# Setup order at the head of a four-layer kernel: POOL's memsets after DVE's setup, two waits moved, two ACT tables loaded beforehand

## The diff under test

POOL waits for `s_set` = "win", the last step of DVE's setup, before its first memset. PE's strand L no longer waits for "cst" at its start; instead it waits for "l0" (the scaled weights) in element 0's first layers, where these are read. ACT asks for the table LE at the start of strand L, and for EO in element 0's `att0` before the wait for the product "uzg".

```diff
@@ tensor_engine: ffn0
                 hc, hp = hA[:, PAD:], hA[:, PAD - 1:PAD - 1 + T]
+                if j.b == 0:
+                    eng.wait_ge(s_set, SET["l0"])
                 eng.wait_ge(*j.dve("h"))
                 mm(PL, wk1, hc, stop=False)
@@ tensor_engine: strand_l
                 eng.wait_ge(s_w[0], 16)
-                eng.wait_ge(s_set, SET["cst"])
                 for (b, n), j in jl.items():
@@ scalar_engine: att0
                 u, z, g, a = (tL[0:32, i, :] for i in (1, 2, 3, 0))
+                if j.b == 0:
+                    use(EO)
                 eng.wait_ge(*j.pe("uzg"))
@@ scalar_engine: strand_l
             def strand_l():
+                use(LE)
                 eng.wait_ge(s_set, SET["eps"])
@@ pool_engine
+            eng.wait_ge(s_set, SET["win"])
             eng.memset(Qs[:, :, :], 0.0).then_inc(s_setg, 1)
```

## The program it belongs to

```
# x_prev: x one step back in time; LN: layer norm
k   = relu(xk @ W_k.T) ** 2            # xk = mu_k * h + (1 - mu_k) * h_prev, h = LN(x)
x   = x + sigmoid(xr @ W_r.T) * (k @ W_v.T)
...
u, z, g = split(rmsnorm(LN(x)) @ W_in + b_in)
ut, dt  = tanh(u @ W_x + b_x), sigmoid(z @ W_dt + b_dt)
h_t     = (1 - dt_t) * h_(t-1) + dt_t * ut_t
```

## Baseline

| what | before |
|---|---|
| median of 3 runs (lowest, highest) | 2948.31 us (2947.48, 2950.14) |
| the profiled execution's own time; its span | 2950.97 us; 2949.2 us |
| PE, DVE, ACT, POOL busy | 83%, 81%, 58%, 56% |
| table loads at L1374 | 165 of 1283 ns |
| chain that ended last | DVE 30%, PE 26%, ACT 14%, issue 14%, POOL 10% |

### Its profile

How to read it: one execution, slowest core, us unless ns; L and a number is a source line. 1 busy time by engine, 2 the same in 40 slices (tenths; PEclk the granted TensorE clock), 3 DMA queues, 4 the chain that set the end, 5 groups by cost and what they waited for, 6 DMA issues and landing times.

```text
span 2949.2 us, 30410 instructions
## 1 busy us (share of the span) xinstructions
PE 2451.3 (83%) x8616; PEld 879.6 (30%) x8616; DVE 2374.8 (81%) x3435; ACT 1712.2 (58%) x2864; POOL 1657.1 (56%) x1305
## 2 busy tenths in 40 slices
PE   5667776878879987898879988997879898988897
PEld 1222322323332332223322323233322333333222
DVE  3488899888899989999898999989899987256261
ACT  3557545763847666484848576584728372633443
POOL 3377485683835768486837686586837681121102
PEclk8898877789989989998989989998899999999898
DMA  2133232132322324132312332232323331121101
GB/s 92 44 104 107 79 124 87 56 100 92 101 79 75 103 81 130 67 122 76 125 53 96 96 112 97 73 123 83 125 63 113 98 112 34 55 73 58 42 21 65
DMA packets 160408, 253.40 MB, mean 86 GB/s; under 512 B 20208, under 2 KB 58224, under 8 KB 159984
## 3 DMA queue, kind: packets, MB, share of 16 engines
q1 hardware_dynamic: 160240, 251.45, 26.5%
HBM read 233.81 MB, written 16.52 MB: 85 GB/s over the span
## 4 chain that ended last, share of the span: by engine, by line
DVE 30%; PE 26%; ACT 14%; issue 14%; POOL 10%; DMA 3%; SPq 3%; POOLq 0%; DVEq 0%; ACTq 0%
PE ps L525 26%; DVE nmx L1247 8%; DVE rh L1327 7%; POOL rb L1708 4%; ACT tN L1599 3%; ACT ps L1653 3%; DMA cr<-shares 2%; ACT L1374 2%; SPq L1808 2%; POOL rh L1698 2%; DVE rh L1333 2%; DVE xib L1313 2%; POOL tF L1729 1%; POOL tF L1722 1%; DVE tF L1183 1%
## 5 line engine op out<-in xcount | busy, mean ns | idle before, releaser
L1327 DVE TENSOR_TENSOR_SCAN rh<-ps,rb 128x512 f32<-128x512 f32 x512 | 623.1, 1217 | 107.7 <-ACT ps L1653 99.8
L1247 DVE TENSOR_REDUCE nmx<-ps 128x1 f32<-128x512 f32 (+3 forms) x864 | 530.7, 662 | 55.6 <-PE ps L525 54.5
L1599 ACT ACTIVATE tN<-ps 128x512 f32<-128x512 f32 (+1 forms) x896 | 462.3, 571 | 138.6 <-PE ps L525 136.9
L1708 POOL TENSOR_TENSOR rb<-duf,bs 128x512 f32<-128x512 f32 x256 | 396.9, 1567 | 139.6 <-DVE rh L1327 135.7
L525 PE MATMUL ps<-tN,strip 128*64 128x512 f32 (+3 forms) x2048 | 472.8, 553 | 1.8 <-DVE hN L1270 1.8
L1698 POOL TENSOR_TENSOR rh<-rh,cs 128x512 f32<-128x512 f32 x208 | 313.8, 1511 | 267.8 <-DVE rh L1327 266.3
L1708 POOL TENSOR_TENSOR rb<-dub,bs 128x512 f32<-128x512 f32 x256 | 386.4, 1527 | 69.6 <-DVE rh L1327 50.2
L525 PE MATMUL ps<-hF,W 128*128 128x512 f32 x592 | 336.7, 652 | 63.7 <-DVE tF L1179 32.3
L525 PE MATMUL ps<-Ks,Qs 128*128 128x512 bf16 (+3 forms) x1024 | 306.6, 366 | 69.8 <-DVE nmx L1247 63.4
L1722 POOL TENSOR_TENSOR tF<-tF,cr 128x512 f32<-128x512 f32 x128 | 181.7, 1421 | 276.3 <-DVE tF L1183 183.2
L525 PE MATMUL ps<-tF,W 128*128 128x512 f32 x544 | 294.8, 634 | 34.4 <-POOL tF L1729 24.3
(11 more groups left out here) (250 smaller groups left out, 3694.7 us busy)
## 6 DMA issues: line engine op xcount, KB each, us to landing
cr<-shares SPq DMA_DIRECT2D x256, 256.0 KB, 3.3
bs<-rowsf SPq DMA_DIRECT2D x128, 256.0 KB, 3.6
cs<-rowsf SPq DMA_DIRECT2D x128, 256.0 KB, 3.2
bs<-rowsb SPq DMA_DIRECT2D x128, 256.0 KB, 3.6
cs<-rowsb SPq DMA_DIRECT2D x128, 256.0 KB, 3.3
parts<-spl SPq DMA_DIRECT2D x32, 384.0 KB, 2.8
Qs<-parts SPq DMA_DIRECT2D x384, 32.0 KB
Ks<-parts SPq DMA_DIRECT2D x384, 32.0 KB
```

Source lines behind the costliest of these rows:

```text
L1247: red(nmx[:, 4 * qt + 2 * (i // 4) + a, i % 4:i % 4 + k], o[:, 0:k * nk].rearrange("p (k c) -> p k c", k=k), AX.X, ALU.max, negate=True).t ...
L1327: eng.tensor_tensor_scan(rh[n % NH][:, g, :], PS, rb[n % NBB][:, g, :], 0.0, ALU.mult, ALU.add).then_inc(s_h, 1)
L1599: act(tN[m % NP][:, a, 0:nq], PA[a][:, 0:nq], ACT.Exp).then_inc(s_ex, 1)
L1708: tt(rb[n % NBB][:, g, :], du[p][:, g, :], bs[n % NB][:, :], ALU.mult).then_inc(s_bp, 1)
```

## Forecast, written ahead of the run

The prediction took POOL's in-order memsets, ending near 28.4 us, to bound the first addition in the program's head; 6.4 + 1.3 - 1.2 = 6.5 us gained gave 2941.8 us, range 2936.5 to 2946.0.

## Timing with the edit

The edit hardly moved the run time (-0.41%).

The changed kernel took 2941.45 us (median of 7 runs, 2936.04 to 2944.41) against 2950.14 us for the kernel before in the same comparison (7 runs, 2947.48 to 2958.95): ratio 0.9959, 95% interval 0.9947 to 0.9972. This ratio is not the quotient of the two medians, which is 0.9971. The profiled execution took 2944.41 us, the longest of the seven.

A forecast was written before the change was run, and what follows sets the result against it.

The forecast's parts named there:

- The term for the addition: End of the first layer: POOL's first addition, held by memsets until about 28.4 us, starts about 6.4 us earlier than 34.87.
- DVE's waits: First layer: even if DVE's two operations wait up to 3.6 us each, the strand's data are ready before POOL's addition.
- The table load: Load in the chain at 45.17 us: done in ACT's wait for PE instead, 1.28 us gained.
- The load at the start: Start of the strand: this load is hidden too, but ahead of the wait for POOL, so worth nothing.
- The clock: PE behind the first addition: after idling about 8 us it resumes at the slow clock, costing about 1.2 us over two products.
- The likeness that the forecast drew on: PE after idling would be slow as at 19.72 us: 2.05 us for a pair, against 1.10 at 36.41.
- The way to the other side: Later stages: unlucky PE clock and interleaving, half a per cent slower clock eats the head's gain; about 2950 us.

## Review

### Why the prediction was right, and where its sizes were off

**The forecast and the measured time.** Forecast was 2941.8 us, from a sum of 6.5 us: 6.4 for an earlier addition that ends the first layer, 1.3 for a table load out of the chain, less 1.2 for PE's slower clock after a longer wait. The two traces differ by 6.66 us at the second addition and by 6.6 us in the span, and the median was 2941.45 us. That the absolute time fits so closely is partly luck: the forecast was reckoned from 2948.31 us, the median of three runs, and later runs of the kernel before had medians of 2950.14 and 2952.70 us. The medians differ by about 9 us.

**The main cause.** What makes the kernel faster is that POOL's first addition to X, which ends the first layer, starts at 27.38 instead of 34.87 us; the strand and the stages behind it move with it, by 6.66 us at the second addition, which ends the recurrence, and by 6.6 us at the end of the span. It is 7.49 us and not the 14 us by which PE starts earlier, because POOL works in order and its memsets, begun at 7.80 us behind DVE's setup, last until 27.35. Two runs show it. With POOL's wait alone, PE starting 1.8 us later and two table loads back in its way, the addition still came at 27.20, and the kernel took 2946.62 us, ratio 0.9980. With all of the change, but the same memsets placed behind the addition, it came at 19.63, and the kernel took 2934.5 us, ratio 0.9938.

**The term for the addition, 6.4 us forecast, measured 7.49.** The forecast let the addition wait for memsets of 20.0 us behind a setup that ends at 8.3. The mechanism was right, its size a little low. DVE's setup ended at 7.74 us and not at the estimated 8.3, since an operation takes 0.13 to 0.29 us with no memset beside it; the row the estimate came from, 0.41 us, still had the small memsets running. And the memsets took 19.55 us instead of 20.03, mostly because the first four on the strips took 1.38 us together, against 1.76 when DVE's casts ran beside them.

**DVE's waits, at most 3.6 us each in the forecast's margin.** There were none: the layer's two operations on DVE, the product with the reciprocal root at 11.80 us and the gate at 19.11, took 0.69 us each, both in the middle of memsets (11.37 to 14.87 and 18.49 to 21.99). The margin was harmless, but its ground was wrong: not every DVE operation waits for a memset.

**The table load, 1.28 us forecast, measured 1.28.** It moved into ACT's wait for PE, and the function that needed it starts 0.02 us after the one before. With the load put back, that gap is 1.31 us. The load at the start was forecast to be worth nothing, and no gain from it shows: with it put back as well, the first addition was no later (27.20 us).

**The clock, 1.2 us forecast, measured 2.1.** This is the term that was mis-sized. Between the two additions the changed kernel needs 24.76 us against 23.93, although a load of 1.28 us is gone: 0.83 + 1.28 = 2.11 us. The forecast counted about 1.2 us over two products. Three pairs of products were slow: after the change they took 2.05, 1.96 and 1.56 us (at 28.89, 32.17 and 36.80), before it 1.10 (at 36.41) and these two:

```profile
38.75 1.12 PE L525 MATMUL ps<-rL,W 128*128 128x512 f32 x2 [0.59 <-ACT rL L1422]
...
42.63 1.10 PE L525 MATMUL ps<-tL,W 128*96 128x512 f32 x2 [2.11 <-DVE tL L1008]
...
58.80 1.26 POOL L1676 TENSOR_TENSOR X<-X,tL 128x512 f32<-128x512 f32 x1 [22.67 <-DVE tL L1025]
```

Counted from the first addition, what ACT does with each of them starts 0.92, then 0.73, then 0.47 us later, 2.12 us in all; behind the function with the load, both kernels take the same 12.34 us to the second addition. The granted clock of the whole stretch fell from 0.69 to 0.57. It had fallen to 0.50 while PE was idle, from 24 us on. The likeness that the forecast drew on was a loose one: at the program's first pair, at 19.72 us, the granted clock reads 1.00 although the pair took 2.05 us. Nor is this a fixed price: in a second profile of the changed kernel the clock there was 0.65 and the stretch 23.04 us, which makes it 0.39 us. Sum of the measured terms: 7.49 + 1.28 - 2.11 = 6.66 us.

**What the forecast didn't see: the two halves don't add.** It took POOL's wait for the carrier of the gain. Without that wait, with the other edits alone, the kernel reached the second addition at 51.15 us, between the 50.04 and 52.14 of the whole change, and the ratio was 0.9968, level with the 0.9970 and 0.9959 of the whole. There the first addition is later (31.30), since the identity that PE's filler products use still waits for DVE. But PE comes out of the first layer without a long pause (1.68 us idle instead of 9.17), has a granted clock of 0.95, and does the recurrence in 19.85 us. In these profiles POOL's wait buys an earlier addition, by 3.9 to 4.3 us, and pays with 3.2 to 4.9 us of the recurrence. That the long pause slows the products right behind it is shown; that it explains all of the 3.2 to 4.9 us is not, for the kernel before had a pause as short (1.71 us) and a granted clock of 0.69.

**The way to the other side** that the forecast named, an unlucky clock in the stages behind, did not happen, but it is of the right size for the spread: behind the second addition seven profiles took between 2886 and 2897 us, with 2890.4 and 2890.1 for the kernel before and 2890.5 and 2893.3 for the changed one. What stays open is the size of the gain to about 2 us: traces give 6.7 to 8.8 us in the head, the ratios of the two comparisons 12 us (8 to 16) and 9 us (5 to 12), and no later stage shows a gain that would make up the difference. Part of it may be chance: the medians of the first comparison differ by only 8.7 us, and the execution profiled there, at 2944.41 us, was the longest of the seven of the changed kernel (median 2941.45).

### What to carry to other kernels

An engine that works in order turns a long job without a deadline into a bound for whatever stands behind it; when such a job is delayed to free another engine, look first for its next urgent instruction, and put the job behind that one rather than ahead of it. Here the time that PE waited for the job cost a second time: its granted clock was 0.50 when it resumed, and, the table load set aside, the recurrence took 2.1 us more than before in one profile and 0.4 us more in another. And parts of a change that lift different bounds of one stretch need not add up (here POOL's wait alone gave 0.9980, the rest alone 0.9968, both together 0.9970): time each alone.

### What the runs showed of the hardware

POOL's memsets stop some DVE operations and not others. Beside them a tensor_scalar or cast of 128 x 128 from SBUF to SBUF ended only about when the memset did, after 2.7 to 3.6 us, against 0.22 to 0.29 us without; a tensor_tensor of 128 x 512 with both inputs in SBUF took 0.69 us, and a scan of 32 x 512 1.21 us, alongside memsets of 3.5 us. The Trainium skill, page "SBUF — State Buffer", section "Who interferes with whom", draws this line: copy, cast and tensor_scalar can enter the modes that use the pair of ports shared with GpSimd, and an operation with two SBUF inputs contends "with a GpSimd instruction that reads SBUF, not with one that only writes it". The traces here agree on both counts, 3.60 us for the one and 0.69 us for the other.

PE's granted clock in one stretch of some 20 to 25 us, the recurrence, lay anywhere from 0.57 to 0.95. What PE did before mattered: after an idle time of 5.64, 8.45 or 9.17 us a pair of products took 2.05 us (the 1.2 GHz level), after one of 1.7 us 1.10 (2.4 GHz). But the pause just before a pair doesn't settle its level. At 53.54 us of the changed kernel a pair took 2.04 us after only 0.88 us of idle time, since the granted clock had been 0.50 from 38 us on; and two profiles of one and the same kernel had 0.57 and 0.65 in that stretch, which was 1.72 us of its time. What made the level fall in the middle of a recurrence, no run here shows.

The granted clock on the profile doesn't show every slow product. Over the first pair of the program it reads 1.00, before and after the change, while the pair took 2.05 and 2.04 us; later pairs of the same shape took 1.10.
